# Loads that carry several steps, shorter half stages, and rests ahead of the next heads, in an adjacency product with layer norm

**Profile.** The page is one execution under the profiler, slowest core; times in us unless marked ns, Lnnn a source line. Parts: engine busy times, 40 slices in busy tenths (PEclk is TensorE's granted clock), DMA queues, the critical chain, the costliest instruction groups (busy, mean ns, idle before and its releaser), DMA issues.

```text
span 133.4 us, 1357 instructions; the slowest of 8 cores (131.5 to 133.4 us)
## 1 busy us (share of the span) xinstructions
PE 104.6 (78%) x488; PEld 84.1 (63%) x488; DVE 89.8 (67%) x90; ACT 75.8 (57%) x69; POOL 1.1 (1%) x9
## 2 busy tenths in 40 slices
PE   0058679579375999898849878999999899979860
PEld 0035558367154788575537656888887699969860
DVE  0233638377165999496947488958976678988862
ACT  4162555480629485666465747395757657788321
POOL 3000000000000000000000000000000000000000
PEclk9999999977997799999986999999999999999999
DMA  3999999999999999999999999999999999993011
GB/s 88 166 318 253 305 349 346 339 330 346 301 365 335 324 328 326 343 325 327 348 348 323 317 349 351 316 315 348 337 333 334 319 306 326 342 319 133 3 44 39
DMA packets 8790, 38.88 MB, mean 292 GB/s; under 512 B 976, under 2 KB 1744, under 8 KB 6608
## 3 DMA queue, kind: packets, MB, share of 16 engines
q1 hardware_dynamic: 8784, 38.80, 89.6%
HBM read 38.27 MB, written 0.52 MB: 291 GB/s over the span
## 4 chain that ended last, share of the span: by engine, by line
DMA 54%; PE 17%; ACT 12%; DVE 9%; issue 4%; SPq 2%; DVEq 0%; ACTq 0%
DMA raw<-adj 54%; PE acc L483 15%; ACT head L335 11%; DVE rest L428 6%; SPq L257 2%; PE rows L534 1%; ACT normed L310 1%; DVE stats L365 1%; DVE rstd L399 0%; DVE std L394 0%; DVE ratio L389 0%; DVE mean_var L370 0%; ACT normed L345 0%; PE tail L483 0%; DVE centered L446 0%
## 5 line engine op out<-in xcount | busy, mean ns | idle before, releaser
L428 DVE TENSOR_TENSOR rest<-raw,head 128x1024 fp32r<-128x1024 f32 (+4 forms) x48 | 77.4, 1634 | 34.3 <-ACT head L335 27.0
L335 ACT CAST head<-raw 128x1024 fp32r<-128x1024 f32 (+4 forms) x48 | 65.4, 1380 | 44.3 <-DMA raw<-adj 30.4
L483 PE MATMUL acc<-head 128*128 128x512 f32 x56 | 18.0, 449 | 12.2 <-ACT head L335 12.2
L483 PEld LDWEIGHTS acc<-head 128*128 128x128 f32 x56 | 10.8, 205 | 17.5 <-ACT head L335 15.8
L483 PE MATMUL acc<-head,rest 128*128 128x512 f32 x56 | 18.8, 420 | 0.0
L483 PE MATMUL acc<-rest,head 128*128 128x512 f32 x56 | 18.2, 408 | 0.0
L483 PE MATMUL acc<-head,own_head 128*128 128x512 f32 x16 | 7.3, 545 | 10.6 <-ACT head L335 10.6
L483 PE MATMUL tail<-head,late_head 128*128 128x256 f32 x52 | 13.7, 295 | 1.2 <-ACT head L335 1.1
L483 PEld LDWEIGHTS acc<-head,rest 128*128 128x128 f32 x56 | 11.7, 209 | 2.7
L483 PE MATMUL tail<-head,late_rest 128*128 128x256 f32 x52 | 13.1, 283 | 0.0
L483 PEld LDWEIGHTS acc<-rest,head 128*128 128x128 f32 x56 | 11.3, 201 | 2.6
(11 more groups left out here) (55 smaller groups left out, 56.1 us busy)
## 6 DMA issues: line engine op xcount, KB each, us to landing
raw<-adj SPq DMA_DIRECT2D x14, 1152.0 KB, 19.3
raw<-adj SPq DMA_DIRECT2D x28, 512.0 KB, 19.3
raw<-adj SPq DMA_DIRECT2D x3, 1024.0 KB, 14.1
raw<-x_late SPq DMA_DIRECT2D x3, 512.0 KB, 18.2
own<-x_own SPq DMA_DIRECT2D x2, 256.0 KB, 7.4
residual<-h SPq DMA_DIRECT2D x1, 512.0 KB, 23.4
last_x<-x_late SPq DMA_DIRECT2D x1, 256.0 KB, 21.5
raw<-adj SPq DMA_DIRECT2D x1, 256.0 KB, 18.4
```

What stands on the lines that cost most here:

```text
L335: nc.scalar.copy(head_of(load), raw_of(load)).then_inc(head_ready, 1)
L428: nc.vector.tensor_tensor(rest_of(load), raw_of(load), head_of(load).bitcast(fp32), ALU.subtract).then_inc(rest_ready, 1)
L483: last = nc.tensor.matmul(bank, x_part(i, first + j), ring[:, at + cols.start:at + cols.stop], start=opens, stop=closes and ends)
```

**Timings so far.**

| what | value |
|---|---|
| median of 3 runs | 135.32 us (134.41 to 135.49) |
| the profiled execution's own time | 135.15 us |
| its span, slowest core | 133.4 us (the cores: 131.5 to 133.4) |
| mean granted TensorE clock by core | 0.949 to 0.974 |
| busy: TensorE / VectorE / ScalarE | 104.6 / 89.8 / 75.8 us |
| loaded data, and its queue's share of the 16 DMA engines | 38.80 MB, 89.6% |
| loads of adj into `raw`: 14 with x, then 28 of 4 blocks' halves or 2 blocks | 1152 KB, 512 KB |
| median time from issue to landing of both | 19.3 us |
| share of the chain that ended last: DMA / TensorE / ScalarE / VectorE | 54 / 17 / 12 / 9% |

**Reference program.**

```python
ALPHA = 0.1                                   # x, h: (8192, 128); adj: (8192, 8192); all float32
y = x + (1.0 - ALPHA) * (adj @ x) + ALPHA * h
m, v = mean(y, axis=-1), var(y, axis=-1)
out = (y - m) / sqrt(v + 1e-5)
```

**Patch.**

- A load may carry several steps. In the stage with x, pieces have one block and two of them share a load, whose rows stay at 9 KB. Late x comes in tiles of 4 blocks, each at the head of a load that also carries two pieces of group 0 (rows of 10 KB); only the last tile has its own load. The pieces of group 1 share loads in pairs (rows of 8 KB), down to the last of the low half; that one and the high half's are loaded one by one.
- Group 1 keeps all its 512 rows up to block 44; its halves begin there, and not at block 36.
- TensorE multiplies the rests of a piece ahead of the heads of the next, from the stage with x on.
- Copies, transposes, statistics, roots and normalisation have new places among the pieces; group 0's normalisation goes one chunk at a time.

The core of the diff (in ScalarE's and VectorE's loops `load` becomes `step`, with the wait on `landed[LOAD_OF[step]]`; the host lays the data out to match):

```diff
@@ -26,7 +26,8 @@
 OWN_SIZES = [C, C]
 LATE_FROM = 36
-LATE_SIZES = [8, 8, 8, 4]
+LATE_SIZES = [4] * 7
+HALVES_FROM = 44
 DIRECT_BLOCKS = LATE_SIZES[-1]
 DIRECT_FROM = KS - DIRECT_BLOCKS
 OWN = sum(OWN_SIZES)
...
@@ -34,10 +35,11 @@
 ALONE = [1, 1, 2, 2, 2]
-WITH_X = [2] * 14
+WITH_X = [1] * 28
 FIRST = [2] * 14
-LOW_HALF = [4] * 7
-HIGH_HALF = [4] * 5 + [2] + [1] * 2
+SECOND = [2] * 4
+LOW_HALF = [4] * 5
+HIGH_HALF = [4] * 3 + [2] + [1] * 2
 def pieces_of(gs, k, sizes, row, row_end):
...
@@ -54,11 +56,13 @@
 PIECES += pieces_of((0, 1), OWN, WITH_X, 0, C)
 X_TO = len(PIECES)
 PIECES += pieces_of((0,), LATE_FROM, FIRST, 0, C)
+SECOND_FROM = len(PIECES)
+PIECES += pieces_of((1,), LATE_FROM, SECOND, 0, C)
 LOW = len(PIECES)
-PIECES += pieces_of((1,), LATE_FROM, LOW_HALF, 0, PART)
+PIECES += pieces_of((1,), HALVES_FROM, LOW_HALF, 0, PART)
 HIGH = len(PIECES)
-PIECES += pieces_of((1,), LATE_FROM, HIGH_HALF, PART, C)
-LAST_OF = [LOW - 1, X_TO - 1]
+PIECES += pieces_of((1,), HALVES_FROM, HIGH_HALF, PART, C)
+LAST_OF = [SECOND_FROM - 1, LOW - 1]
 OPENS_HALF = [LOW, HIGH]
 END_OF_HALF = [HIGH - 1, len(PIECES) - 1]
...
-OWN_BEFORE = {0: 0, 3: 1}
-LATE_BEFORE = {9: 0, 12: 1, 15: 2, 18: 3}
-H_BEFORE = 7
-LOADS = []
-for n in range(len(PIECES)):
-    if n in OWN_BEFORE:
-        LOADS.append(("own", OWN_BEFORE[n]))
-    if n in LATE_BEFORE:
-        LOADS.append(("late", LATE_BEFORE[n]))
-    LOADS.append(("adj", n))
-AT = {load: i for i, load in enumerate(LOADS)}
-RINGED = [load for load in LOADS if load[0] == "adj" or load[0] == "late" and load[1] < len(LATE_SIZES) - 1]
+def step_columns(step):
+    what, n = step
+    if what == "own":
+        return OWN_SIZES[n] * F
+    return LATE_SIZES[n] * F if what == "late" else columns(n)
+
+
+
+LOADS = [(("own", 0),), (("adj", 0),), (("adj", 1),), (("adj", 2),), (("own", 1),), (("adj", 3),), (("adj", 4),)]
+LOADS += [(("adj", n), ("adj", n + 1)) for n in range(X_FROM, X_TO, 2)]
+LOADS += [(("late", n), ("adj", X_TO + 2 * n), ("adj", X_TO + 2 * n + 1)) for n in range(len(LATE_SIZES) - 1)]
+LOADS += [(("late", len(LATE_SIZES) - 1),), (("adj", SECOND_FROM - 2), ("adj", SECOND_FROM - 1))]
+LOADS += [(("adj", n), ("adj", n + 1)) for n in range(SECOND_FROM, HIGH - 1, 2)]
+LOADS += [(("adj", n),) for n in range(HIGH - 1, len(PIECES))]
+STEPS = [step for load in LOADS for step in load]
+AT = {step: i for i, step in enumerate(STEPS)}
+LOAD_OF = {step: n for n, load in enumerate(LOADS) for step in load}
+H_AFTER = LOAD_OF["adj", X_FROM + 2]
+LAST_X = ("late", len(LATE_SIZES) - 1)
+RINGED = [n for n, load in enumerate(LOADS) if load[-1][0] == "adj"]
+DRAM_ENDS = dict(zip(RINGED, np.cumsum([P * sum(map(step_columns, LOADS[n])) for n in RINGED]).tolist()))
+DIRECT_ENDS = (DRAM_ENDS[RINGED[-1]] + np.cumsum([P * P * blocks for _, _, blocks in DIRECTS])).tolist()
...
+RAW_PLACE, RAW_OVER = around([sum(map(step_columns, LOADS[n])) for n in RINGED], RAW_COLUMNS)
 RAW_PLACE = dict(zip(RINGED, RAW_PLACE))
-RAW_NEEDS = {load: AT[RINGED[over]] + 1 if over >= 0 else 0 for load, over in zip(RINGED, RAW_OVER)}
+RAW_NEEDS = {n: AT[LOADS[RINGED[over]][-1]] + 1 for n, over in zip(RINGED, RAW_OVER) if over >= 0}
 HEAD_PLACE, HEAD_OVER = around([columns(i) for i in range(len(PIECES))], HEAD_COLUMNS)
...
-RESIDUAL_AT, LAY_AT = 9, 11
-COPY_AT = [LOW + 2, X_TO + 3]
-ROOT_AT = [LOW + 7, HIGH + 6]
-NORMALISE_AT = [LOW + 9, LOW + 10]
-VAR_AT = [LOW + 5, HIGH + 4]
-STD_AT = [LOW + 8, HIGH + 7]
+RESIDUAL_AT, LAY_AT = X_FROM + 8, X_FROM + 12
+COPY_AT = [SECOND_FROM + 2, LOW + 2]
+TURN_AT = [SECOND_FROM + 3, HIGH + 3]
+VAR_AT = [SECOND_FROM + 4, HIGH + 4]
+ROOT_AT = [SECOND_FROM + 6, HIGH + 5]
+STD_AT = [SECOND_FROM + 6, HIGH + 5]
+NORMALISE_AT = [SECOND_FROM + 7, SECOND_FROM + 8, SECOND_FROM + 9, SECOND_FROM + 10]
 LAST_T_AT = HIGH + 2
-TURN_AT = [LOW + 4, HIGH + 3]
...
@@ -243,19 +259,19 @@
         @block.sync
         def _(sp):
-            for load in LOADS:
-                what, n = load
-                if load in RAW_NEEDS and RAW_NEEDS[load]:
-
-                    sp.wait_ge(rest_ready, RAW_NEEDS[load])
-                if what == "own":
-                    source = x_own[:, own_columns(n)]
-                elif what == "late":
-                    source = x_late[:, late_columns(n)]
+            for n, load in enumerate(LOADS):
+                if n in RINGED:
+                    if n in RAW_NEEDS:
+
+                        sp.wait_ge(rest_ready, RAW_NEEDS[n])
+                    place = raw[:, RAW_PLACE[n]]
+                    width = sum(map(step_columns, load))
+                    source = adj[DRAM_ENDS[n] - P * width:DRAM_ENDS[n]].rearrange("(p w) -> p w", p=P)
                 else:
-                    source = adj[ENDS[n] - P * columns(n):ENDS[n]].rearrange("(p w) -> p w", p=P)
-                sp.dma_start(raw_of(load), source).then_inc(landed[load], 16)
-                if load == ("adj", H_BEFORE - 1):
+                    place = raw_of(load[0])
+                    source = x_late if load[0] == LAST_X else x_own[:, own_columns(load[0][1])]
+                sp.dma_start(place, source).then_inc(landed[n], 16)
+                if n == H_AFTER:
                     sp.dma_start(residual[:, :], h).then_inc(h_landed, 16)
             for n, (_, _, blocks) in enumerate(DIRECTS):
...
@@ -325,14 +341,14 @@
                         if i == ROOT_AT[u]:
                             make_half_std(u)
                     if i in NORMALISE_AT:
-                        at = NORMALISE_AT.index(i) * PART
-                        normalise(0, at, at + PART)
-
-                act.wait_ge(landed[load], 16)
+                        at = NORMALISE_AT.index(i)
+                        normalise(0, at, at + 1)
...
@@ -491,10 +507,9 @@
                 if i < X_FROM:
                     pe.wait_ge(rest_ready, AT["own", first // C] + 1)
-                if X_TO <= i < LOW:
-                    tile = (first + blocks - 1 - LATE_FROM) // LATE_SIZES[0]
-
-                    pe.wait_ge(rest_ready, AT["late", tile] + 1)
+                if X_TO <= i < SECOND_FROM:
+
+                    pe.wait_ge(rest_ready, AT["late", late_tile_of(first + blocks - 1)] + 1)
                 for j in range(blocks):
                     multiply(i, j, x_head, head, HEAD_PLACE[i], opens=(j == 0 and (i == 0 or i in OPENS_HALF)))
                     if not x_columns(i):
@@ -552,13 +567,16 @@
                         last = turn(1, c, last_t, c == PART - 1)
                     last.then_inc(rows_ready[1], 1)
+                rests_first = i > X_FROM
+                if rests_first:
+                    multiply_rests(i - 1)
                 multiply_heads(i)
-                if i > 0:
+                if i > 0 and not rests_first:
                     multiply_rests(i - 1)
                 if i == LAY_AT:
                     lay_residual()
...
```

More of the change, by code:

```diff
@@ L47, in pieces_of @@
         k += size
-    assert k in (OWN, LATE_FROM, DIRECT_FROM, KS)
+    assert k in (OWN, LATE_FROM, HALVES_FROM, DIRECT_FROM, KS)
     return pieces
@@ L75, in columns @@
     return x_columns(i) + blocks * len(gs) * (row_end - row) * P
-ENDS = np.cumsum([P * columns(i) for i in range(len(PIECES))]).tolist()
-DIRECT_ENDS = (ENDS[-1] + np.cumsum([P * P * blocks for _, _, blocks in DIRECTS])).tolist()
-OWN_BEFORE = {0: 0, 3: 1}
-LATE_BEFORE = {9: 0, 12: 1, 15: 2, 18: 3}
-H_BEFORE = 7
-LOADS = []
-for n in range(len(PIECES)):
-    if n in OWN_BEFORE:
-        LOADS.append(("own", OWN_BEFORE[n]))
-    if n in LATE_BEFORE:
-        LOADS.append(("late", LATE_BEFORE[n]))
-    LOADS.append(("adj", n))
-AT = {load: i for i, load in enumerate(LOADS)}
-RINGED = [load for load in LOADS if load[0] == "adj" or load[0] == "late" and load[1] < len(LATE_SIZES) - 1]
+def step_columns(step):
[17 more added lines that the diff above has]
+DIRECT_ENDS = (DRAM_ENDS[RINGED[-1]] + np.cumsum([P * P * blocks for _, _, blocks in DIRECTS])).tolist()
 def around(sizes, ring_columns):
@@ L106, in around @@
     return places, over
-RAW_PLACE, RAW_OVER = around([columns(i) if what == "adj" else LATE_SIZES[i] * F for what, i in RINGED], RAW_COLUMNS)
+RAW_PLACE, RAW_OVER = around([sum(map(step_columns, LOADS[n])) for n in RINGED], RAW_COLUMNS)
 RAW_PLACE = dict(zip(RINGED, RAW_PLACE))
-RAW_NEEDS = {load: AT[RINGED[over]] + 1 if over >= 0 else 0 for load, over in zip(RINGED, RAW_OVER)}
+RAW_NEEDS = {n: AT[LOADS[RINGED[over]][-1]] + 1 for n, over in zip(RINGED, RAW_OVER) if over >= 0}
 HEAD_PLACE, HEAD_OVER = around([columns(i) for i in range(len(PIECES))], HEAD_COLUMNS)
 REST_PLACE, REST_OVER = around([columns(i) for i in range(len(PIECES))], REST_COLUMNS)
-RESIDUAL_AT, LAY_AT = 9, 11
-COPY_AT = [LOW + 2, X_TO + 3]
-ROOT_AT = [LOW + 7, HIGH + 6]
-NORMALISE_AT = [LOW + 9, LOW + 10]
-VAR_AT = [LOW + 5, HIGH + 4]
-STD_AT = [LOW + 8, HIGH + 7]
+RESIDUAL_AT, LAY_AT = X_FROM + 8, X_FROM + 12
[5 more added lines that the diff above has]
+NORMALISE_AT = [SECOND_FROM + 7, SECOND_FROM + 8, SECOND_FROM + 9, SECOND_FROM + 10]
```

(82 more changed lines are left out.)

**Predicted.** The prediction took the stream of loads to bound the kernel, with DMA share 0.99 to 1.00 from 50 to 110 us. It summed 135.3 - 0.8 (stream) - 0.6 (end) = 133.9 us, range 132.2 to 135.7 in 8 cases of 10.

**Effect.** The kernel now needs 0.72% more time.

The change made the kernel slower by 0.7%: the ratio of its time to that of the kernel before is 1.0072, with a 95% interval of 1.0046 to 1.0099. The medians of 13 runs each are 136.05 us (135.15 to 137.27) and 135.24 us (134.41 to 136.25). I had forecast 133.9 us, about 1% faster.

A forecast was written before the change was run, and what follows sets the result against it.

The forecast's parts named there:

- The stream: Loads from 70 to 110 us: wider rows run as the 9 KB rows do, gaining about 0.8 us.
- The end: After the loads stop: earlier first-group statistics and reciprocals and spread ScalarE normalisation gain about 0.6 us.
- only two small pieces behind the statistics instead of four: Second group's low half: statistics and reciprocals stay before the last rests, with fewer pieces behind; no separate size given.
- The last 7 us: The kernel's final 7 us: claimed to stay as they are.
- TensorE's order: Rests ahead of next heads: frees buffers sooner but lets TensorE wait for VectorE; counted as nothing.
- The strongest rival: Late x burdens vector engines in group 0's stage; backlog reaches the end, costs 2 us: 137.3 us; slower by over 1%: 0.14.
- The range: Whole kernel's time: 132.2 to 135.7 us in 8 cases of 10.

**Why the forecast of a faster kernel was wrong.**

**The main cause.** The new places of the low half's last work took back what the stream gained. Its last sum, transposes, statistics and root stand 4, 3, 2 and 1 pieces ahead of the end, instead of 6, 5, 4 and 2. TensorE reaches the transposes only after 60 matmuls in a row (at 124.32 us on the slowest core), ScalarE waits 2.74 us for the variance, and the last head and rest, whose data had been there since 121.67 us, wait with it. With the end of the kernel before put back and the wide loads kept, the last rest came 4.3 us behind the last landing (mean of the cores) and the time was 0.998 of that of the kernel before; with the late places alone added to that, 5.0 us and 1.0102. The change itself is at 4.95 us and 1.0072. So of the 0.95 us by which this lag grew over the 4.0 us of before, the places make about 0.7. Another part of the loss is about 0.35 us outside the spans of the cores (median 2.17 us against 1.81), which every variant of the change with small pieces shows and no run explains.

**The stream: minus 0.8 us. Right in kind and about in size, but lost on the way.** The rate from 60 to 118 us rose from 328.3 to 331.9 GB/s as the mean of the cores, 1.1%, some 0.6 us. With one load for each step, the rest of the change kept, it was 327.8 again and the last landing 0.9 us later, yet that kernel took 1.0078, like the change: its last rest followed the last landing after 3.95 us instead of 4.95. A pair of pieces lands together and its second waits for the first; and TensorE reached the low half's transposes no earlier with the quicker stream (122.5 us against 122.3). The runs don't tell how much each of the two took. The Trainium skill's page "DMA: Bandwidth & Descriptors", section "Measured (HBM→SBUF, 128 partitions, SWDGE, issued from GpSimd)", asks for transfers of at least 1 MiB for 75% of the peak or more. Its direction agrees with these runs, but with many loads under way the step from loads of 512 KB and less to 1 MB and over, with rows twice as wide or more, was worth 1.3% here (327.8 against 331.9 GB/s), and nothing in the time of this kernel.

**The end: minus 0.6 us. This is the step that failed.** The prediction read VectorE's timeline, saw the first group's statistics move forward, and booked that as gained. They did move, by 1.1 and 2.2 us. It also wrote that the second group's low half would keep "only two small pieces behind the statistics instead of four", and gave that no price. That was the term which decided. The statistics do not wait for VectorE's own order alone, but for TensorE's transposes, which wait for all the matmuls in front of them. The kernel before had some slack there: its transposes came 1.3 us ahead of the last landing (mean of the cores). Two pieces nearer the end, and with a fuller TensorE, they came 2.1 us behind it. Seen from the last landing in the ring, the last rest came 1.04 us later on the slowest core, where 0.6 us earlier had been booked.

**The last 7 us: right.** From the last rest to the end it is 6.92 us before and 6.94 after.

**TensorE's order: counted as nothing. The runs show no loss by it.** The strongest rival had late x on the vector engines and heads held behind rests fill the end with a backlog, 137.3 us. With the heads ahead again the ratio was 1.0101, no better. The vector engines were not more burdened either: from 70 to 110 us VectorE was busy for 30.0 us against 30.4 before, ScalarE for 26.5 against 25.9. The direction of the rival came true, its cause did not.

**The range** ended at 135.7 us, just under the measured 136.05: it allowed for the gains to fail, not for a loss of 1 us at the end. The miss is as large as the 0.35 us outside the spans, which the profile does not cover. That the time stays within 1% had a chance of 0.36.

The Trainium skill's page "Perfetto Trace Analysis", section "Optimization Strategy", says that a kernel can have several regimes, each with another most-contended engine. This case's trace agrees: the DMA engines are at a share of 0.99 to 1.00 from 50 to 110 us, and from 116.72 to 124.55 us the chain of waits lies on TensorE.

**What to carry to other kernels.**

When work of a finished unit is set among the pieces of the next, its distance from the end must be counted on the engine that feeds it: list the matmuls that stand ahead of its transposes, and price the wait that every later instruction on ScalarE and VectorE inherits by their fixed order. Larger loads quickened the full stream here, but they land as lumps, and earlier data is worth nothing while another engine holds up the end: measure them by the time of the last use, not by GB/s. A term that a forecast notices ("two pieces instead of four") needs a price, even if it is a rough one.

**What the runs showed that I had not expected.**

- A stream that is 1.3% quicker (331.9 against 327.8 GB/s) was worth nothing in time, since with the finer loads the last rest followed the last landing 1.0 us sooner.
- The time outside the spans was 1.75 to 1.93 us in 41 runs of the kernel before, and 2.13 us or more in 12 of the change, though the programs have 1357 and 1360 instructions. It is some four tenths of the loss (0.36 of 0.81 us by the medians), and the profile does not cover it.
- The mean granted clock of TensorE rose from 0.96 to 0.988. Between 30 and 50 us of the profiled execution it was 0.88 before, some of the time at 1.2 GHz and not 2.4, and 1.00 after (with a dip to 0.91 between 10 and 30 us instead, where it was 0.95 before); TensorE was 15.49 us busy of 20 there before, so it had room, and the DMA share was 1.00 in both.
